# Self-attention's heads handled tile by tile behind the projections, and the second feed-forward weight rounded in two places

**Trace summary.** One profiled execution on the slowest core, in us unless ns is written; L12 is line 12 of the kernel. 1 busy time (PEld: TensorE's weight loads), 2 busy tenths in 40 slices (PEclk: granted clock), 3 DMA queues, 4 the chain that ended last, 5 costly groups with the idle time before them and its releaser, 6 DMA issues. The chain is left out here.

```text
span 2550.3 us, 39092 instructions
## 1 busy us (share of the span) xinstructions
PE 2338.6 (92%) x12103; PEld 1183.5 (46%) x12103; DVE 2264.0 (89%) x2235; ACT 1971.8 (77%) x2205; POOL 304.1 (12%) x317
## 2 busy tenths in 40 slices
PE   6999999979999995899999999999999998839696
PEld 3655555545555552344444444444444444723272
DVE  3799999999999998899999999999999997770487
ACT  3788888868888885798989898989999883348274
POOL 1112221222221210300000000000000002001000
PEclk9999999989999996999999999999999999969898
DMA  5334333424333431888888889897888773557000
GB/s 189 124 128 165 127 136 125 166 80 157 140 132 127 157 115 61 207 192 192 197 194 193 194 190 206 185 206 182 198 194 191 183 161 128 186 181 170 1 1 33
DMA packets 222846, 388.43 MB, mean 152 GB/s; under 512 B 22928, under 2 KB 121488, under 8 KB 213648
## 3 DMA queue, kind: packets, MB, share of 16 engines
q1 hardware_dynamic: 213680, 321.26, 42.7%
q0 software_dynamic: 9072, 66.06, 13.5%
HBM read 205.71 MB, written 115.47 MB: 126 GB/s over the span
## 5 line engine op out<-in xcount | busy, mean ns | idle before, releaser
L806 ACT ACTIVATE a_pr<-a_sps 128x1024 f32<-128x1024 f32 x1024 | 966.1, 1039 | 130.2 <-PE a_sps L719 128.0
L846 DVE TENSOR_TENSOR a_total<-a_pr,a_total 128x1024 f32<-128x1024 f32 x882 | 1014.3, 1227 | 17.6 <-ACT a_pr L806 17.6
L383 ACT ACTIVATE c_copied<-c_sps 128x1024 bf16<-128x1024 f32 x640 | 634.8, 1024 | 162.8 <-PE c_sps L442 149.5
L719 PE MATMUL a_sps<-a_qs,a_ks 98*128 98x512 f32 x2048 | 593.3, 419 | 17.3 <-DMA a_ks<-keys_low 12.9
L719 PEld LDWEIGHTS a_sps<-a_qs,a_ks 98*128 98x128 f32 x2048 | 349.8, 188 | 416.1 <-ACT a_pr L806 345.4
L732 PE MATMUL a_ops<-a_pr,a_v 128*32 128x512 f32 x4096 | 520.4, 603 | 0.0
L480 DVE TENSOR_REDUCE c_direct<-c_sps 128x2 f32<-128x1024 f32 x384 | 460.2, 1219 | 23.9 <-PE c_sps L442 23.3
L489 DVE TENSOR_TENSOR c_top<-c_copied,c_top 128x2048 bf16<-128x2048 bf16 x300 | 364.8, 1217 | 0.7 <-ACT c_copied L383 0.7
L416 PE MATMUL c_pps<-context_parts,context_wk 128*128 128x512 f32 x1152 | 336.0, 419 | 20.4 <-DVE c_kl L474 14.0
L422 PE MATMUL c_pps<-context_wv,context_parts 128*128 128x512 f32 x1152 | 336.2, 419 | 0.0
L442 PE MATMUL c_sps<-c_kh,context_qh 32*128 32x512 f32 x2048 | 293.1, 504 | 27.8 <-DVE c_direct L480 24.8
(11 more groups left out here) (195 smaller groups left out, 1335.5 us busy)
## 6 DMA issues: line engine op xcount, KB each, us to landing
a_ks<-keys_high SPq DMA_DIRECT2D x512, 128.0 KB, 3.7
a_last_total<-a_pr POOLq DMA_DIRECT2D x63, 1024.0 KB, 8.3
keys_high<-c_kh SPq DMA_DIRECT2D x32, 1024.0 KB, 4.4
keys_low<-c_kl SPq DMA_DIRECT2D x32, 1024.0 KB, 6.7
values<-c_vs SPq DMA_DIRECT2D x32, 1024.0 KB, 8.0
a_ks<-keys_low SPq DMA_DIRECT2D x256, 128.0 KB, 4.1
a_v<-values SPq DMA_DIRECT2D x128, 256.0 KB, 4.5
context_cx<-in_context SPq DMA_DIRECT2D x32, 768.0 KB, 4.2
```

Source lines behind the costliest of these rows:

```text
L383: act.activation(copied[:, a // 2 % 2, a % 2, :], s_ps[SLOTS[s * NS + n]][:, :, :].rearrange("p e k -> p (e k)"), ACT.Copy).then_inc(s_cop ...
L719: last = pe.matmul(s_ps[SLOTS[u]][:, e, :], ks[:, s, j, t * P:(t + 1) * P], qs[:, r, j, :], start=True, stop=True)
L806: act.activation(pr[:, place(u), :, :], s_ps[SLOTS[u]][:, :, :], ACT.Exp).then_inc(exp_done, 1)
L846: dve.tensor_tensor(part, pr[:, place(u), :, :], part, ALU.add).then_inc(summed, 1)
```

**Timings so far.**

| | before |
|---|---|
| median of 3 runs, us | 2556.24 |
| the profiled execution's own time, us | 2552.16 |
| its span, us | 2550.3 |
| TensorE busy in the span | 92% |
| VectorE busy | 89% |
| ScalarE busy | 77% |
| GpSimd busy | 12% |
| mean granted TensorE clock (share of full speed) | 0.961 |

**Task.**

```python
q = (x_norm @ w_q).reshape(B, T, HEADS, HEAD_DIM).transpose(0, 2, 1, 3)
k = (x_norm @ w_k).reshape(B, T, HEADS, HEAD_DIM).transpose(0, 2, 1, 3)
v = (x @ w_v).reshape(B, T, HEADS, HEAD_DIM).transpose(0, 2, 1, 3)
q = _l2_normalize(q)                    # x / max(norm, 1e-12), over the 32 of a head
k = _l2_normalize(k)
align = jnp.einsum('bhqd,bhkd->bhqk', q, k)
resonance = 0.5 + 0.5 * jnp.tanh((align - COLLAPSE_THRESHOLD) * SHARPNESS)
gate_q = 0.25 + 0.75 * jax.nn.sigmoid(jnp.einsum('bhtd,d->bht', q, g_q))
gate_k = 0.25 + 0.75 * jax.nn.sigmoid(jnp.einsum('bhtd,d->bht', k, g_k))
modulation = resonance * gate_q[..., :, None] * gate_k[..., None, :]
fused = jnp.einsum('bhqk,bhkd->bhqd', modulation, v)
...
def weight_quant(w):                    # for w1 and w2, 2048 x 512 each
    scale = 1.0 / jnp.clip(jnp.mean(jnp.abs(w)), 1e-05)
    return jnp.clip(jnp.round(w * scale), -1, 1) / scale
```

**Modification.**

`normalise_heads` is gone. A class `SelfHeads` does its work for tile t - 1 inside `project_self` while the projections of tile t run. Per tile: ScalarE copies q and k out and squares them from PSUM; VectorE sums the squares; GpSimd takes the inverse root with a power of -0.5, scales k and q, and multiplies k with its gate vector; TensorE turns k, then q, then computes the queries' logits, all in one PSUM bank; ScalarE and VectorE write the high and low parts, which are stored tile by tile; GpSimd gates v. The three PSUM banks of the projections become two. The first group's parts for attention are loaded within `project_self` (at tile 5). Of the second feed-forward weight, 8 pieces are now rounded in `attend_self`, one after each group, from 8 buffers of its own; the 16 sums and the other 8 pieces stay in `project_self`, 4 sums in each of the first 4 tiles and 2 pieces in each of the others.

```diff
+class SelfHeads:
...
+    def store(self, sp, t):
+        b, q = divmod(t, TPS)
+        for i in (self.KEYS, self.QUERIES):
+            sp.wait_ge(self.low_done, self.order(i, t))
+            for part, a in enumerate((self.high, self.low)):
+                sp.dma_start(self.parts_d[2 * i + part][:, b * G:(b + 1) * G, q * P:(q + 1) * P],
+                             a[:, i, :, :].bitcast(F32)).then_inc(self.stored[i], 16)
...
+    def take(self, act, i, t, source):
...
+        act.activation(self.squares[:, i, :], source, ACT.Square).then_inc(self.p_copied, 1)
+
+    def sum_squares(self, dve, t):
+        dve.wait_ge(self.p_copied, 3 * t + 2)
...
+        dve.tensor_scalar(root, root, 1e-24, None, ALU.max).then_inc(self.clipped, 1)
+
+    def normalise(self, pool, t):
...
+        pool.tensor_tensor(root, root, self.half.broadcast_to(root.shape), ALU.pow).then_inc(self.rooted, 1)
+        pool.wait_ge(self.rooted, t + 1)
+        pool.wait_ge(self.out_copied, 2 * t + 2)
+        for i in (self.KEYS, self.QUERIES):
+            heads = self.heads(i, t)
+            pool.tensor_tensor(heads, heads, self.root[:, t % 2, i, :].unsqueeze(2).broadcast_to([P, NH, HD]),
+                               ALU.mult).then_inc(self.hat_done, 1)
...
+        pool.tensor_tensor(self.product[:, :].rearrange("p (h d) -> p h d", d=HD), self.heads(self.KEYS, t),
+                           self.gk[:, :].unsqueeze(1).broadcast_to([P, NH, HD]), ALU.mult).then_inc(self.product_done, 1)
...
+    def turn(self, pe, i, t, ident):
+        pe.wait_ge(self.hat_done, self.order(i, t))
+        if i == self.QUERIES:
+            pe.wait_ge(self.low_done, self.order(self.KEYS, t))
+        elif t:
+            pe.wait_ge(self.q_gated, t)
...
+    def high_part(self, act, i, t):
+        act.wait_ge(self.turned, self.order(i, t))
+        if t:
+            act.wait_ge(self.stored[i], t * 32)
...
@@ project_self, SyncE
+                for t in range(NT):
+                    if t < AHEAD:
+                        for n in range(t * SUMS, (t + 1) * SUMS):
+                            quantiser.load(sp, n + quantiser.RING)
...
+                    if t:
+                        heads.store(sp, t - 1)
+                    if t == TPS + 1:
+
+                        heads.have_stored(sp, TPS)
+                        sp.wait_ge(quantiser.taken, quantiser.SUMMED)
+                        stacks.load(sp, 0)
@@ project_self, VectorE
                     if t + AHEAD < NT:
+
+                        piece = t * SUMS
                         outputs(t + AHEAD)
+                        if t:
+                            heads.sum_products(dve, t - 1)
                         once(t + AHEAD)
+                        quantiser.sum(dve, piece)
                         twice(t + AHEAD)
...
+                        if t:
+                            heads.low_part(dve, KEYS, t - 1)
+                        quantiser.sum(dve, piece + 1)
+                        quantiser.sum(dve, piece + 2)
+                        if t:
+                            heads.low_part(dve, QUERIES, t - 1)
+                        quantiser.sum(dve, piece + 3)
                     else:
...
+                    heads.sum_squares(dve, t)
@@ project_self, TensorE
-                            pe.wait_ge(p_copied, 3 * (t - 1) + i + 1)
+                            pe.wait_ge(p_copied, n - 1)
...
                         last.then_inc(p_done, 1)
...
+                        if t:
+                            heads_behind(i, t - 1)
...
+                for i in range(3):
+                    heads_behind(i, NT - 1)
...
-def normalise_heads(nc, ident, g_q, g_k, q_sb, k_sb, parts_d, gate, gT, spare):
...
@@ attend_self, SyncE
                 for n in range(BG):
                     if n >= 2:
                         sp.wait_ge(s_done, (n - 1) * NU)
...
+                    if n:
+                        stacks.load(sp, n)
+                    quantiser.load(sp, quantiser.LATE + n)
@@ attend_self, VectorE
-                dve.tensor_tensor(v_heads, v_heads, gate[:, :].unsqueeze(2).broadcast_to([P, NT * NH, HD]),
-                                  ALU.mult).then_inc(v_gated, 1)
...
                     dve.tensor_tensor(fT[:, bg, :], o_ps[bg % 2][:, :], gT[:, bg, :], ALU.mult).then_inc(f_done, 1)
+                    quantiser.ternary(dve, quantiser.LATE + bg, quantiser.LATE + bg + 1)
```

More of the change, by code:

```diff
@@ L877, in __init__ @@
         self.loaded = [m.sem(f"loaded{i}") for i in range(self.RING)]
+        self.late = [m.sem(f"late{i}") for i in range(self.PIECES)]
         self.taken, self.total_done, self.step = m.sem("taken"), m.sem("total_done"), m.sem("step")
@@ L885, in w, with landing @@
     def w(self, n):
-        return self.rings[n // self.SUMMED][n % self.RING]
+        return self.rings[n // self.SUMMED][n % self.RING] if n < self.LATE else self.rings[2][n - self.LATE]
+    def landing(self, n):
+        return self.loaded[n % self.RING] if n < self.LATE else self.late[n - self.LATE]
     def load(self, sp, n):
@@ L1008, in _, with __init__, place, begin @@
                     projection.tensor(pe, t, y_ps[t % 2], source)
-def project_self(nc, x_sb, ident, projection, source, w_q, w_k, w_v, gammaT, betaT, q_sb, k_sb, v_sb, quantiser):
+class SelfHeads:
+    QUERIES, KEYS = 0, 1
+    PASSES = ((0, 0), (0, 1), (1, 0))
+    def __init__(self, m, g_q, g_k, q_sb, k_sb, v_sb, gT, gate, parts_d):
+        self.g_q, self.g_k, self.v, self.gT, self.gate, self.parts_d = g_q, g_k, v_sb, gT, gate, parts_d
+        self.q_and_k = (q_sb, k_sb)
+        self.p_copied, self.v_gated = m.sem("p_copied"), m.sem("v_gated")
+        self.gate_done, self.affine = m.sem("gate_done"), m.sem("affine")
+        self.stored = [m.sem(f"stored{i}") for i in range(2)]
+    @staticmethod
+    def place(m):
+        return [m.sb("high", [P, 2, KQ, P], F32R), m.sb("low", [P, 2, KQ, P], F32R),
+                m.sb("squares", [P, 2, D]), m.sb("product", [P, D])]
+    def begin(self, m, bank, half, half_set, places):
+        self.bank, self.half, self.half_set = bank, half, half_set
+        self.high, self.low, self.squares, self.product = places
+        self.gk, self.gcol = m.sb("gk", [P, HD]), m.sb("gcol", [P, 1])
+        self.gmp = [m.sb(f"gmp{i}", [P, P], F32R) for i in range(2)]
+        self.root = m.sb("root", [P, 2, 2, NH])
+        self.g_loaded, self.mask_set, self.step, self.gm_done = m.sem("g_loaded"), m.sem("mask_set"), m.sem("step"), m.sem("gm_done")
+        self.out_copied, self.summed, self.clipped, self.rooted = m.sem("out_copied"), m.sem("summed"), m.sem("clipped"), m.sem("rooted")
+        self.hat_done, self.product_done, self.key_logits = m.sem("hat_done"), m.sem("product_done"), m.sem("key_logits")
+        self.turned, self.high_done, self.low_done = m.sem("turned"), m.sem("high_done"), m.sem("low_done")
+        self.q_logits, self.q_gated = m.sem("q_logits"), m.sem("q_gated")
+    def order(self, i, t):
+        return 2 * t + (1 if i == self.KEYS else 2)
+    def tile(self, i, t):
+        return self.q_and_k[i][:, t % 2, :]
+    def heads(self, i, t):
+        return self.tile(i, t).rearrange("p (h d) -> p h d", d=HD)
+    def load_gates(self, sp):
+        sp.dma_start(self.gk[:, :], every_partition(self.g_k)).then_inc(self.g_loaded, 16)
+        for j in range(J):
+            sp.dma_start(self.gcol[j * HD:(j + 1) * HD, :], self.g_q.rearrange("(n a) -> n a", a=1)).then_inc(self.g_loaded, 16)
+    def store(self, sp, t):
[5 more added lines that the diff above has]
+                             a[:, i, :, :].bitcast(F32)).then_inc(self.stored[i], 16)
+    def have_stored(self, sp, tiles):
+        for i in range(2):
+            sp.wait_ge(self.stored[i], tiles * 32)
+    def mask(self, pool):
+        mask = self.squares[:, 0, 0:P]
+        pool.memset(mask, 0.0).then_inc(self.mask_set, 1)
+        pool.wait_ge(self.mask_set, 1)
+        for j in range(J):
+            pool.memset(mask[j * HD:(j + 1) * HD, j * HD:(j + 1) * HD], 1.0).then_inc(self.mask_set, 1)
+        pool.wait_ge(self.mask_set, J + 1)
+    def gate_matrix(self, dve):
+        mask, gm = self.squares[:, 0, 0:P], self.squares[:, 1, 0:P]
+        dve.wait_ge(self.g_loaded, (J + 1) * 16)
+        dve.wait_ge(self.mask_set, J + 1)
+        dve.tensor_scalar(gm, mask, self.gcol[:, 0:1], None, ALU.mult).then_inc(self.step, 1)
+        dve.wait_ge(self.step, 1)
+        dve.tensor_copy(self.gmp[0][:, :], gm).then_inc(self.step, 1)
+        dve.wait_ge(self.step, 2)
+        dve.tensor_tensor(self.gmp[1][:, :], gm, self.gmp[0][:, :].bitcast(F32), ALU.subtract).then_inc(self.gm_done, 1)
+    def take(self, act, i, t, source):
+        act.activation(self.tile(i, t), source, ACT.Copy).then_inc(self.out_copied, 1)
+        if t == 0:
+            act.wait_ge(self.gm_done, 1)
+        else:
+            act.wait_ge(self.summed, t)
+        act.activation(self.squares[:, i, :], source, ACT.Square).then_inc(self.p_copied, 1)
```

(141 more changed lines are left out.)

237 lines of the change are left out of this document (57 added, 180 removed).

**Effect.** Change in run time: +0.58%.

The changed kernel took 2569.38 us (median of 4 runs, 2564.72 to 2571.16) against 2555.11 us of the kernel before (4 runs, 2551.46 to 2557.47): a ratio of 1.0058 with a 95% interval of 1.0046 to 1.0070, so it is slower by 14.3 us. The profiled executions differ by 19.1 us (spans of 2569.4 and 2550.3 us).

What follows compares the result with a forecast made beforehand. TensorE was taken to bound the projections, VectorE close behind and bounding the heads, ScalarE attention. Gap -46, projections +20, late weight pieces +4 sum to -22 us, so 2534 us, between 2514 and 2550; faster by over 0.3%: 0.87.

Steps and rivals of the forecast that it cites:

- The gap between projections and attention: Between projections and attention: 60.3 us without projection or attention shrinks to 14 us for the last tile and barrier, saving 46 us.
- What the projections give back: In the projections: turns, logits, splits, sums and waits for GpSimd add 20 us, about 11 of it in tiles 1 to 3.
- the term for GpSimd: In the projections' tiles: GpSimd's products stand behind an inverse root, given no time, and two scalings of 1.28 us each.
- VectorE's wait for GpSimd's product: In projection tiles where VectorE had little room, it also waits for GpSimd's products; part of the 20 us added.
- Attention with its output projection: Attention stays bound by ScalarE, 67.7 of 77.4 us; late weight pieces' DMA load and the last rounding before the barrier add 4 us.
- The way to the other side that was named, the stores of the tile before: Projections: splits wait for the previous tile's stores, 7 us in each of 7 tiles, giving 2563 us; no chance of its own.

**Why the prediction was wrong.**

The forecast was 2534 us, within 2514 to 2550, and faster. The measured time is 2569.38 us, 14.3 us slower than before. The main cause is one operation to which the sum gave no time, GpSimd's power of -0.5: 5.42 us in each tile, and VectorE and TensorE wait for what stands behind it.

**The gap between projections and attention, said to shrink from 60.3 to 14 us: right in size, in part by luck.** It measured 15.0 us, a saving of 45.2 us against the 46 of the sum. But the 14 us were for scaling, turns, splits, logits, sigmoid and barrier, and these alone took 9.9 us, as the kernel with a multiplication in the power's place shows; the power, which was not in the 14, made up the rest.

**What the projections give back, said to be 20 us: wrong, and the main miss.** It was 46.4 us (90.7 to 137.1), which is the whole gain. The step that failed is the term for GpSimd: the inverse root was named among what VectorE waits for but not priced, and only the two scalings got a duration. The power of -0.5 over 128x32 takes 5.42 us, 43.4 us over 8 tiles. It stands in a circle: VectorE's clip of the sums of squares, then the power, two scalings and a product on GpSimd, the root of the input's normalisation behind them in its queue, then VectorE's own work up to the next clip, 19.0 us in the first tiles. With this one operation made a multiplication, 0.24 us in the same place, the kernel took 2539.13 us, 30.2 us less than the changed kernel and 16 us less than the one before. So the power alone turned a gain into a loss. Without it the projections gave back 19.5 us (110.2 against 90.7), close to the 20 of the sum. The trace of before did hold the price: 0.59 us for 1 column and 1.68 for 8 give 5.4 for 32. Its 32 columns are few against the 512 of a product, but each costs far more.

The Trainium skill, on its page "GPSIMD Engine Reference", section 3.1, gives 4497 ns for a tensor_tensor addition of 2048 float32 on this engine; divided by 2048 that is an estimate of 2.2 ns an element of a partition. The trace agrees for products: 1.05 to 1.29 us for 512, 2.0 to 2.5 ns each. The power took 156 ns for each further column, some 60 to 80 times as much, so that rate fits the multiplications here and not the power.

**VectorE's wait for GpSimd's product, said to be what lengthens its tiles: seen, but not the cause by itself.** It came to 35.0 us, and with the multiplication in the power's place to 5.6. Moving the sum of products and the splits behind other work removed that wait and made the kernel 6 us slower (2575.40 us); cutting the power in two, so that the product came earlier, left it at 2570.01 us. In both the wait moved to the input's root, queued behind the power, and to transposes that TensorE did late, and in both operations got slower that now ran side by side on VectorE and GpSimd (VectorE busy 91.0 us in the projections instead of 83.7 in the first, the power 50.7 us instead of 43.4 in the second). Neither order took the power's time off the circle.

**Attention with its output projection, said to lose 4 us: too small, 16.3 measured.** Attention lost 11.5 us. ScalarE's own work, named as the bound, stayed at 68 us; what grew are its waits for TensorE's scores, from 7.9 to 19.4 us, the 11.5 us of the stage, and TensorE waits for loads there. The late loads of the second weight share the DMA engines with the groups' loads: with seven of the eight left out, the stage went from 91.4 to 83.1 us, TensorE's wait for the groups' loads from 11.5 to 5.7, and the kernel from 2569.38 to 2562.58. The step that failed is the 4 us put on these loads and the last rounding beside a DMA share of 0.71: it is too small, as TensorE already waited 3.9 us for the groups' loads in the kernel before. The output projection lost 4.8 us: VectorE's last rounding stands ahead of the barrier, TensorE idles 3.0 us before the first matmul where it idled 1.2, and its granted clock over the stage is then 0.90 where it was 1.00, with matmuls of 592 ns of which the slowest took 1191. The lower clock is not the sure price of that idle time: with the power cut in two, TensorE idled 3.0 us too, the clock stayed at 1.00 and the stage took 30.6 us. The feed-forward layer, which the sum left out, lost 2.7 us more; its granted clock was 0.81 where it was 0.84, but no run isolated that.

**The way to the other side that was named, the stores of the tile before: not it, though its time was near.** The forecast priced it at 2563 us. In the changed kernel ScalarE's first halves of the splits waited 33.6 us for TensorE's turns and for no store (us in total, times, longest):

```profile
ACT heads_high L1163 <- PE s_hps L1156: 33.6, 10, 7.6
```

And with the stores untouched the multiplication alone won 30.2 us. A time close to the measured one does not make a mechanism right.

With both mis-sized costs cut (the multiplication for the power, one late load for eight) the kernel took 2530.20 us, near the 2534 of the sum. Part of that is errors of both signs: by its profile the gap gave 50.1 us and not 46, the projections took back 21.4 and not 20, and attention with its output projection some 9 and not 4.

**What to carry to other kernels.**

Price the cheap-looking operation of every engine that the change puts into a circle of waits, in its own operation and with its own growth per column; here two sizes in the trace of before gave 5.4 us for the 5.42 measured. An engine that was busy 12% overall before the change can still set the pace once it stands between two others in each tile. And where a stage already waits for loads now and then, a further load on the same DMA engines is not free, whatever the mean share says.

**What was not expected of the hardware.**

- GpSimd's power costs by the column: 0.57 to 0.59 us for 128x1 (once 2.46), 1.66 to 1.68 for 128x8, 2.90 for 128x16 (up to 4.61 with VectorE's roundings beside it), 5.42 for 128x32 (once 5.85); a multiplication of 128x32 took 0.24 us.
- Some operations of VectorE and GpSimd took longer when they ran side by side. With VectorE's weight work moved beside GpSimd's scalings, its scaling of a 128x1024 piece went from 0.75 us to 1.20 (means of four), and GpSimd's scaling of the queries from 1.05 us to as much as 1.50.
- The clock at the start of a run of matmuls differed after the same idle time. In the kernel before, after 1.2 us of idle time, the 64 matmuls of the output projection were busy 27.7 us at a granted clock of 1.00. In the changed kernel, after 3.0 us, they took 30.66 us at 0.90: 6.6 us for the first eight at a granted clock of 0.55, then 3.4 us for each eight at 1.00. With the power cut in two, also after 3.0 us, they took 27.7 us at 1.00. So the idle time alone does not decide it; what does, no run shows.
